# One-hot blocks for one table at a time in a DLRM tower with tables looked up by matmul

### What does this kernel compute?

```python
e = jnp.stack([tbl_0[ids[:, 0]], ..., tbl_25[ids[:, 25]]], axis=1)          # 512 x 26 x 128
combined = jnp.concatenate([e, r_dense_x[:, None, :]], axis=1)              # 512 x 27 x 128
interact = jnp.einsum('bfd,bgd->bfg', combined, combined)
z = interact[:, _TRIU_I, _TRIU_J]                                           # pairs above the diagonal
h = jnp.concatenate([z, r_dense_x], axis=1)
h = jnp.maximum(h @ W_top1 + b_top1, 0.0)                                   # 479 -> 512
h = jnp.maximum(h @ W_top2 + b_top2, 0.0)                                   # 512 -> 256
y = h @ W_top3                                                              # 256 -> 1
```

### What was edited?

The one-hot blocks are made for one table at a time, so that an instruction writes 256 columns instead of 512 and there are eight per table instead of eight per two tables. TensorE waits for the blocks of the table that it looks up next, and no longer for those of the batch. In u = 0 each table's blocks are made just ahead of the place where that table is split. In tile 1 the blocks of table 2 are made before the gram quarters, and those of tables 3, 4 and 5 stand at the head of quarters 0, 1 and 2 of VectorE's loop.

```diff
@@ look_up, on TensorE @@
-                    pe.wait_ge(onehot_ready, RC * (K * u + (k if (u, b) == (0, 0) else batch_tables(b)[-1]) + 1))
+                    pe.wait_ge(onehot_ready, RC * (K * u + k + 1))
@@ on VectorE @@
             for b in range(1, BATCHES):
-                for i, k in enumerate(batch_tables(b)):
-                    if i == 1:
-                        make_onehots(0, batch_tables(b))
+                for k in batch_tables(b):
+                    make_onehots(0, [k])
                     if k >= WHOLE:
                         split_table(k)
             for t in range(TILES):
...
-                    make_onehots(1, batch_tables(0))
+                    for k in batch_tables(0):
+                        make_onehots(1, [k])
                 if t == 1:
-                    for b in range(1, BATCHES):
-                        make_onehots(1, batch_tables(b))
+                    make_onehots(1, [2])
                 for q in range(QUADS - 1):
+                    if t == 1:
+                        make_onehots(1, [3 + q])
                     if dve_takes_part(t, q):
                         dve.wait_ge(gram_ready, QUADS * t + q + 1)
                         move_gram(copy, q, 0)
```

### What does the profiler show before the change?

The page is one execution under the profiler, slowest core; times in us unless marked ns, Lnnn a source line. Parts: engine busy times, 40 slices in busy tenths (PEclk is TensorE's granted clock), DMA queues, the critical chain, the costliest instruction groups (busy, mean ns, idle before and its releaser), DMA issues.

```text
span 142.3 us, 2109 instructions
## 1 busy us (share of the span) xinstructions
PE 110.7 (78%) x816; PEld 102.1 (72%) x816; DVE 63.1 (44%) x153; ACT 52.3 (37%) x132; POOL 88.8 (62%) x86
## 2 busy tenths in 40 slices
PE   0006928984657988699999799999988599997794
PEld 0005707864557977599989699999887599896692
DVE  6192270032948990951349843012403422367211
ACT  0000000015506339923153984013399522366311
POOL 1577787778887887877779977777777770000000
PEclk9999995999555699999999999999999999999999
DMA  6444444446995443112120011211111120000000
GB/s 63 133 165 143 158 160 159 159 164 192 231 242 145 137 158 110 54 45 58 55 55 23 0 40 52 60 55 55 55 48 44 55 60 18 0 5 0 0 0 1
DMA packets 6378, 11.95 MB, mean 84 GB/s; under 512 B 1965, under 2 KB 3977, under 8 KB 6264
## 3 DMA queue, kind: packets, MB, share of 16 engines
q1 hardware_dynamic: 3410, 6.06, 13.7%
q0 software_dynamic: 2560, 5.25, 13.0%
q10 hardware_dynamic: 399, 0.52, 2.2%
HBM read 11.82 MB, written 0.00 MB: 83 GB/s over the span
## 4 chain that ended last, share of the span: by engine, by line
PE 42%; DMA 25%; ACT 12%; SPq 10%; DVE 5%; issue 4%
DMA raw<-in_table 13%; DMA id_rows<-in_onehot_ids 11%; PE bank_m L391 10%; ACT gram L606 10%; PE bank_t L295 8%; PE bank_g L344 8%; SPq L229 7%; PE bank_g L404 5%; PE bank_g L357 2%; DVE onehot L526 2%; PE bank_t L323 2%; PE bank_m L378 2%; PE bank_g L367 2%; DVE xt L516 1%; ACT pairs L606 1%
## 5 line engine op out<-in xcount | busy, mean ns | idle before, releaser
L259 POOL DMA_INDIRECT x<-in_table,ids_sb x80 | 88.1, 1102 | 27.5 <-issue 24.1
L344 PE MATMUL bank_g<-xt 128*123 128x108 f32 x256 | 30.0, 275 | 3.3 <-ACT gram L606 2.2
L344 PEld LDWEIGHTS bank_g<-xt 128*123 128x123 f32 x256 | 28.3, 187 | 5.4 <-ACT gram L606 3.2
L606 ACT COPY gram<-bank_g 27x216 f32<-27x216 f32 (+1 forms) x58 | 27.6, 475 | 10.7 <-PE bank_g L344 9.9
L295 PE MATMUL bank_t<-onehot,table_hi 125*128 125x256 f32 x72 | 21.8, 331 | 7.6 <-DVE onehot L526 4.2
L286 PE MATMUL bank_t<-onehot,raw 125*128 125x256 f32 x48 | 15.6, 497 | 15.0 <-DVE onehot L526 11.8
L526 DVE TENSOR_SCALAR onehot<-id_rows,row_id 125x512 fp32r<-125x512 int32 (+1 forms) x56 | 21.3, 451 | 11.8 <-DMA id_rows<-in_onehot_ids 8.1
L286 PEld LDWEIGHTS bank_t<-onehot,raw 125*128 125x128 f32 x48 | 12.2, 260 | 17.8 <-issue 15.4
L295 PEld LDWEIGHTS bank_t<-onehot,table_hi 125*128 125x128 f32 x72 | 16.3, 226 | 8.7 <-DVE onehot L526 4.7
L295 PE MATMUL bank_t<-onehot,table_lo 125*128 125x256 f32 x72 | 21.0, 318 | 0.0
L295 PEld LDWEIGHTS bank_t<-onehot,table_lo 125*128 125x128 f32 x72 | 16.5, 229 | 0.0
(11 more groups left out here) (47 smaller groups left out, 87.6 us busy)
## 6 DMA issues: line engine op xcount, KB each, us to landing
raw<-in_table SPq DMA_DIRECT2D x6, 500.0 KB
x<-in_table,ids_sb POOLq DMA_INDIRECT x80, 2.8
w1p_sb<-in_w_pairs SPq DMA_DIRECT2D x1, 840.0 KB, 7.2
id_rows<-in_onehot_ids SPq DMA_DIRECT2D x1, 750.0 KB
w_sb<-in_w SPq DMA_DIRECT2D x1, 512.0 KB, 9.9
id_rows<-in_onehot_ids SPq DMA_DIRECT2D x1, 500.0 KB
dense_sb<-in_dense ACTq DMA_DIRECT2D x1, 256.0 KB, 7.7
w1d_sb<-in_w_dense SPq DMA_DIRECT2D x1, 256.0 KB, 9.7
```

The costliest lines, as they stand in the source:

```text
L259: pool.indirect_dma_start(x[t % 2][:, s - K, :], None, tables[f][:, :], bass.IndirectOffsetOnAxis(ap=ids_sb[:, t, f:f + 1], axis=0)).then_ ...
L344: mm = pe.matmul(bank_g[q % 2][0:FP * (S - 1) + SLOTS, n // GROUP, at:at + SLOTS * S], xt[t % 2].rearrange("d p f -> d (p f)")[:, FP * p0: ...
L606: return act.copy(o, i)
```

### How fast was the old version?

| | us |
|---|---|
| time, median of 3 runs | 143.93 |
| span of the profiled execution | 142.3 |
| TensorE matmul busy | 110.7 (78%) |
| VectorE busy | 63.1 (44%) |
| ScalarE busy | 52.3 (37%) |
| GpSimd busy | 88.8 (62%) |
| one-hot blocks on VectorE (L526), 56 instructions | 21.3 |
| look-up matmuls of tables 0 to 2 in u = 0 (L286), 48 | 15.6 |
| look-up matmuls with high parts (L295), 72 | 21.8 |
| look-up matmuls with low parts (L295), 72 | 21.0 |
| gram matmuls (L344), 256 | 30.0 |

### What was predicted before the run?

The prediction took TensorE's in-order folds in the second half to wait for VectorE's gram copies behind the one-hot blocks. Tile 0's +1.05 us and tile 1's +1.5 us gave +2.55 on 143.93: 146.5 us, range 145.2 to 147.5.

### What happened to the run time?

The kernel now needs 0.94% more time.

The changed kernel takes 144.88 us (median of 5, 144.84 to 145.29). The kernel before took 143.86 us over its five runs, so the ratio is 1.0094 with a 95% interval of 1.0065 to 1.0123: slower by 1.0 us between the medians, and by 0.9 to 1.8 us by the interval.

A forecast was written before the change was run, and what follows sets the result against it.

The forecast's parts named there:

- Step 1: Second half, tile 0: VectorE's gram copies end later, at 63.35 us, so TensorE's fold starts about 63.4, not 62.35: +1.05 us.
- Step 2: Second half, tile 1: four tables' blocks take 10.1 us instead of 6.4, so the fold starts at 86.5, not 85.01: +1.5 us.
- The way to the other side: Second half: 256 wide instructions take about 0.22 us, both waits vanish, leaving about 143.4 us; faster was given 0.05.
- Step 3: First half: table 4's look-up can start near 37.8 us, not 40.80, gaining nothing; slack absorbs any half-clock shift.

The follow-up runs named there:

- Tile 1 alone: The kernel before with only the blocks of tables 2 to 5 of the second half made one table at a time: 143.87 us, ratio 1.0020.
- tile 0 alone: The kernel before with only the second half's blocks of tables 0 and 1 made one table at a time, the look-up waiting for its own: 144.66 us, ratio 1.0065.

### Why the direction and the cause were right, and the size was not

**The main cause.** In tile 0 VectorE makes sixteen narrow blocks where it made eight wide ones, and its last gram copies stand behind them in its list. The run of blocks grew from 3.31 to 5.04 us, VectorE's copies became the last thing that the fold of tile 0 waits for, and TensorE stood idle 1.60 us ahead of the fold (the transposes of the grams), which started 0.99 us later counted from the first block. The kernel before with this part alone took 144.66 us, 0.65% more (0.40 to 0.89). With the pair of tile 0 made wide again inside the changed kernel the time was 144.14 us, within 0.22% (-0.09 to 0.53) of the kernel before. With the same narrow instructions, but those of table 1 behind the copies, it was 144.31 us, 0.39% more (0.15 to 0.64), and the wait ahead of the fold was gone. The time that the blocks take ahead of the copies is what costs.

**Step 1, tile 0: right in mechanism and in size.** The prediction put the fold 1.05 us later, behind VectorE's copies; the profile shows 0.99, with VectorE's copies ending at 62.97 us and the fold starting at 63.02. The earlier start of the look-up did come, 59.25 - 56.65 = 2.60 us after the first block instead of 60.34 - 56.97 = 3.37, and gave nothing, since TensorE works in order and only stood longer ahead of the fold.

**Step 2, tile 1: the step that failed.** The prediction added 1.5 us for the 32 narrow blocks of tile 1, priced at 0.315 us each as read from the blocks that start at 6.63 us. They took 0.264 each, 8.46 us instead of 10.1. VectorE's copies therefore ended at 85.51 us, just before TensorE was through with its own look-up of table 2, whose last matmul started at 85.62, and the fold followed at 85.78: 10.20 us after the first gram instead of 10.16. Some 0.2 us more on VectorE would have made it wait. The price had been read beside running gathers. With the gathers of tiles 1 to 3 left out, blocks in the middle of the kernel took 0.27 us too (16 in 4.29 us), while those at its start, beside gathers, took 0.315. The trace of the kernel before had a sign that tile 1 is different: its 16 wide blocks there ran beside a single gather of 7.04 us. Had the 0.264 been used, the copies' end would have been put at 74.96 + 8.46 + 1.41 = 84.8 us, ahead of the fold at 85.0, and the sum at 145.0 us, near the measured 144.88. The forecast of 146.5 us with a low end of 145.2 was too high by this one term: the median lies 0.3 us under the low end, while the ratio of 1.0094 on the 143.93 us that the forecast started from gives 145.3, just inside it. That the four tables' blocks would still stand in one run, unspread, was right: the profile shows 32 in one stretch, because VectorE has no copies in the first three quarters of tile 1. The way to the other side that the prediction named, narrow blocks at about 0.22 us in the second half, did not come: they took 0.315 in tile 0 and 0.264 in tile 1, and only the wait of tile 1 stayed away.

**Why a block's price depends on the place.** Beside gathers of normal length (0.94 us) a narrow block took 0.315 us; in tile 1 one gather lasted 8.92 us, ended 0.12 us after the last block, and the blocks ran at the speed that they have with no gathers. The Trainium skill, "SBUF — State Buffer", section "SBUF: two separate sides", says that VectorE in its two-port modes and GpSimd take one shared port pair in turn, that whoever comes second is blocked and does not share, and that descriptors of GpSimd's DMAs wait meanwhile. The gather of tile 1 agrees with that, though no row shows in which mode the blocks ran. Tile 0 does not look so: there the gathers kept their 0.94 us and each narrow block lost 0.05 us, while beside the wide blocks of the kernel before the gathers took 1.06 to 1.28 us and a block 0.41 us instead of 0.40. What decides between the patterns is not shown by any run here.

**Step 3, the first half: called free, and nothing in the engines' work says otherwise.** The prediction said that an earlier look-up of table 4 gains nothing, which was right (37.65 us instead of 40.80, and then 5.25 us of idling for table 5's low part), and that a shift of the half clock would be absorbed. With the first half alone changed the kernel took 144.03 us, 0.31% more (0.17 to 0.45). But the span of its instructions was the same as before, 141.9 us in the median of both; the extra 0.3 us stood outside the span, in every run of that build and in no run of the changed kernel, which has the same narrow blocks. So it does not come from the engines' work on these blocks, and where it comes from is open. The half clock did end late, near 51 us instead of 49, in two of the profiled executions with narrow blocks in the first half: with the pair of tile 0 wide again, where 0.3 us were lost at the next look-up, and with table 1's blocks behind the copies. In the changed kernel itself it was back by 48 us, and the grams of tile 0 began at 50.48 us against 50.80 before.

**What stays open.** Tile 1 alone measured 143.87 us, 0.20% (0.01 to 0.38), without any delay in its trace, and the kernel with tile 0's pair wide again has a span of 142.4 us in the median against 142.0 before. Taken by the medians of the spans, tile 0 alone gives 0.9 us, tile 1 alone 0.2 and the first half alone nothing, and the whole change gives 1.1; so the parts add up, but the 0.2 us have no place.

### What carries over to other kernels?

When an instruction is split for an earlier start, look up what stands behind it in the same engine's list: here the start came 0.8 us sooner for one consumer and 1.7 us later for a second one, and the in-order TensorE needed both. Moving the part that is not yet needed behind the copies brought more than half of the loss back without changing an instruction. And take the price of an instruction from the stretch in which it will run, beside the same neighbours: the same 256 wide block cost 0.315 us in one stretch and 0.264 in another, and that turned a forecast delay of 1.5 us into none. Last, when a part alone measures slower and its trace shows no delay, compare the span of the instructions with the device time over all runs: here 0.3 us stood outside the span, and the changed kernel, which contains the part, did not have them.

### What did the hardware show that was not expected?

- One gather on GpSimd lasted as long as VectorE's unbroken run of blocks: 7.04 us beside sixteen wide ones (6.39 us) in the kernel before, 8.92 beside 32 narrow ones (8.46 us) after. The gathers right before and after it took 0.94.
- Halving the width of a block saved only a third of its time: 0.40 us at 512 columns, 0.264 at 256. A line through the two leaves an estimated 0.13 us per instruction that does not depend on width. The Trainium skill, "VectorE: DVE Perf Modes", section "The TRN2 errata — SBUF-src ops pay a fixed extra latency per instruction", says that operations of VectorE that read SBUF pay a fixed cost each, so that many small tiles pay it many times; the two durations here agree.
- The stretch at 1.2 GHz ended at different times from one profiled execution to the next, and the narrow blocks of the first half do not settle when: near 49, 49 and 46 us in the three kernels with wide blocks there, near 48, 49, 51 and 51 us in the four with narrow ones (the one without most gathers left aside).
